# An early second query pair, and 16 warming products of 8 columns in place of 9 of 128, in a two-block transformer kernel

**Profiler page.** The page is one execution under the profiler, slowest core; times in us unless marked ns, Lnnn a source line. Parts: engine busy times, 40 slices in busy tenths (PEclk is TensorE's granted clock), DMA queues, the critical chain, the costliest instruction groups (busy, mean ns, idle before and its releaser), DMA issues.

```text
span 323.9 us, 5472 instructions; the slowest of 8 cores (322.6 to 323.9 us)
## 1 busy us (share of the span) xinstructions
PE 313.5 (97%) x2005; PEld 279.4 (86%) x2005; DVE 228.5 (71%) x406; ACT 217.8 (67%) x374; POOL 149.7 (46%) x110
## 2 busy tenths in 40 slices
PE   6899999999999999999999999999999989999996
PEld 5787899989989989888779999998988879899995
DVE  3697668655653654959688888898998556966754
ACT  3596776675676675668768687787776666856541
POOL 2426783295298395470634362543315443253410
PEclk9999999999999999999999999999999999999999
DMA  4923327736527636160230412203200523575701
GB/s 99 267 76 111 131 68 194 211 117 191 179 85 194 164 103 198 66 177 20 68 130 2 130 67 66 100 33 130 67 0 6 161 95 98 168 238 165 238 8 65
DMA packets 11312, 37.92 MB, mean 117 GB/s; under 512 B 1531, under 2 KB 1787, under 8 KB 11286
## 3 DMA queue, kind: packets, MB, share of 16 engines
q1 hardware_dynamic: 11142, 37.32, 37.8%
q10 hardware_dynamic: 144, 0.26, 0.2%
HBM read 37.05 MB, written 0.52 MB: 116 GB/s over the span
## 4 chain that ended last, share of the span: by engine, by line
PE 81%; DVE 6%; ACT 4%; DMA 3%; issue 2%; POOL 2%; SPq 0%; ACTq 0%
PE PS L138 20%; PE PS L139 19%; PE PS L140 19%; PE PS L370 12%; PE PS L1258 4%; PE PS L416 2%; DVE XN L991 2%; PE PS L1177 2%; DMA RAW<-ctx_t 2%; DMA RAW<-wkv 1%; POOL W_lo L287 1%; ACT W_hi L282 1%; ACT PS L730 1%; DVE NMAX L974 1%; PE PS L1237 1%
## 5 line engine op out<-in xcount | busy, mean ns | idle before, releaser
L287 POOL TENSOR_TENSOR W_lo<-RAW,W_hi 128x1024 fp32r<-128x1024 f32 x38 | 92.4, 2437 | 84.8 <-ACT W_hi L282 83.4
L282 ACT ACTIVATE W_hi<-RAW 128x1024 fp32r<-128x1024 f32 x68 | 71.4, 1056 | 15.4 <-PE PS L140 7.8
L138 PE MATMUL PS<-XTh,W_hi 128*128 128x256 f32 x200 | 56.9, 285 | 0.1
L140 PE MATMUL PS<-XTh,W_lo 128*128 128x256 f32 x200 | 56.6, 283 | 0.0
L139 PE MATMUL PS<-XTl,W_hi 128*128 128x256 f32 x200 | 56.6, 283 | 0.0
L287 DVE TENSOR_TENSOR W_lo<-RAW,W_hi 128x1024 fp32r<-128x1024 f32 x30 | 40.2, 1346 | 15.9 <-ACT W_hi L282 15.4
L138 PEld LDWEIGHTS PS<-XTh,W_hi 128*128 128x128 f32 x200 | 38.3, 192 | 1.1 <-DVE XTl L355 0.5
L139 PEld LDWEIGHTS PS<-XTl,W_hi 128*128 128x128 f32 x200 | 38.3, 192 | 0.6
L140 PEld LDWEIGHTS PS<-XTh,W_lo 128*128 128x128 f32 x200 | 38.3, 192 | 0.0
L370 PE MATMUL PS<-W_hi,CTX_OR_PROBS 128*128 128x512 f32 x128 | 34.9, 396 | 0.0
L730 ACT ACTIVATE PS<-PS,NB,RQ 128x512 f32<-128x512 f32 x32 | 24.0, 749 | 12.6 <-DVE NB L980 12.6
(11 more groups left out here) (170 smaller groups left out, 750.5 us busy)
## 6 DMA issues: line engine op xcount, KB each, us to landing
RAW<-wb SPq DMA_DIRECT2D x24, 512.0 KB, 4.0
RAW<-wd SPq DMA_DIRECT2D x20, 512.0 KB, 3.8
RAW<-wc SPq DMA_DIRECT2D x16, 512.0 KB, 3.8
RAW<-wkv SPq DMA_DIRECT2D x8, 512.0 KB, 4.9
X<-x SPq DMA_DIRECT2D x2, 256.0 KB, 6.0
RAW<-wa SPq DMA_DIRECT2D x1, 256.0 KB, 3.6
RAW<-ctx_t ACTq DMA_DIRECT2D x1, 256.0 KB, 4.0
RAW<-ctx_t SPq DMA_DIRECT2D x1, 256.0 KB, 5.4
```

What stands on the lines that cost most here:

```text
L138: nc.tensor.matmul(out, a_hi, b_hi, start=first, stop=False)
L140: return nc.tensor.matmul(out, a_lo, b_hi, start=False, stop=last)
L282: nc.scalar.activation(W_hi[:, i % RING, :], RAW[:, slot, :], ACT.Copy).then_inc(w_hi, 1)
L287: ops.tensor_tensor(W_lo[:, i % RING, :], RAW[:, raw_of(i)[0], :], f32(W_hi[:, i % RING, :]), ALU.subtract).then_inc(w_lo[LO_ON_VECTOR[i]], 1)
```

**Starting point.**

| | us |
|---|---|
| median of 3 runs | 326.58 |
| lowest, highest | 325.04, 356.86 |
| profiled execution, its own time | 325.62 |
| its span (slowest core; cores 322.6 to 323.9) | 323.9 |
| TensorE busy | 313.5 (97%) |
| VectorE, ScalarE, GpSimd busy | 228.5, 217.8, 149.7 |

**Reference program.**

```python
x = x + tanh(g_xattn[0]) * L0_xattn(layernorm(x), ctx)   # softmax((ctx Wq + bq)(ctx Wk + bk)^T), 512 x 512, applied to x
x = x + tanh(g_ffn[0])   * L0_ffn(layernorm(x))          # silu(gate) * up, then down; inner width 2048
x = x + tanh(g_xattn[1]) * L1_xattn(layernorm(x), ctx)   # 16 heads of 128, rms-normed queries and keys, Wo
x = x + tanh(g_ffn[1])   * L1_ffn(layernorm(x))          # gates: top 2 of 8 experts, plus a shared expert; exact gelu
```

**Change tried.** The warming call makes 16 products whose held side has 8 columns of the identity and whose result has 8 rows; 128 columns are still streamed. The second query pair is projected entirely before the head loop, its second tile into another bank, and the last value block moves behind the transposes of that pair, with its context rows copied beforehand into a tile of their own. The output product of a head waits for the head's high part, and for its low part only ahead of its third product. The two parts of the gate weights lie side by side, so that two products of 16 columns take the place of three of 8; their sum is taken where the logits are copied. In the last layer norm, adding EPS moves from GpSimd to VectorE. Splitting the second biases (B2) moves from head 8 into the expert groups 2 and 3.

```diff
 NCOL = COL_B1 + EXPERT_GROUPS * IC
 RAW_SLOTS, RING = 3, 4
-WARM_UP, KEEP_WARM = 9, (7, 1)
+WARM_UP, KEEP_WARM = 16, (7, 1)
...
 FIRST_RELEASES = {h: [("Wq", h // 2 + 1)] for h in range(1, 12, 2)}
 SECOND_RELEASES = {h: [("Wo", h // 2 - 1)] for h in range(3, 10, 2)}
-FIRST_RELEASES[14] = [("Wo", 4), ("Wq", 7)]
+FIRST_RELEASES[14], SECOND_RELEASES[14] = [("Wo", 4)], [("Wq", 7)]
 SECOND_RELEASES[15] = [("Wo", 5)]
...
         IDENT = sb("IDENT", [P, P])
         COLS = sb("COLS", [P, NCOL])
         GATE_RAW = sb("GATE_RAW", [P, DC, E])
+        with nc.sbuf_tensor("LAST_ROWS", [P, 2, CC, P], F32R) as LAST_ROWS:
+            pass
         B2_RAW = sb("B2_RAW", [B2_ROWS, D])
         TRI = sb("TRI", [P, E, E])
         TG = sb("TG", [P, 4])
...
             nc.vector.bn_aggr(MV[:, t, :], ST[:, t, :]).then_inc(ln_mv, 1)
         def ln_rsqrt(pool, k, t):
-            pool.wait_ge(ln_mv, T * k + t + 1)
-            nc.gpsimd.tensor_scalar(VE[:, t:t + 1], MV[:, t, 1:2], EPS, None, ALU.add).then_inc(ln_ve, 1)
+            if k < 3:
+                pool.wait_ge(ln_mv, T * k + t + 1)
+                nc.gpsimd.tensor_scalar(VE[:, t:t + 1], MV[:, t, 1:2], EPS, None, ALU.add).then_inc(ln_ve, 1)
             pool.wait_ge(ln_ve, T * k + t + 1)
             nc.gpsimd.tensor_tensor(RSTD[:, t:t + 1], VE[:, t:t + 1], NHALF[:, 0:1], ALU.pow).then_inc(ln_rstd, 1)
...
                     pe.wait_ge(w_hi, TILE_AT[(kind, q)] + 1)
                 x, w = ((CTh, wh), (CTl, wh), (CTh, wl))[k]
                 for c in range(CC):
-                    last = nc.tensor.matmul(PS[:, KV_BANK[kv_at(task)], :], x[:, c, rows], w[:, c * 512:(c + 1) * 512],
+                    stationary = LAST_ROWS[:, k % 2, c, :] if task == GAP_FILL[7] else x[:, c, rows]
+                    last = nc.tensor.matmul(PS[:, KV_BANK[kv_at(task)], :], stationary, w[:, c * 512:(c + 1) * 512],
                                             start=c == 0 and k == 0, stop=c == CC - 1 and k == 2)
             return last
...
             kind, q, t = task
             n = kv_at(task)
             bank = KV_BANK[n]
+            if task == GAP_FILL[7]:
+                pe.wait_ge(last_rows, 1)
             if task in (("V", 0, 2), ("V", 0, 3)):
...
         EH = [[KT[:, 2048 * s + 512 * k:2048 * s + 512 * (k + 1)].rearrange("p (i n) -> p i n", i=IC) for k in range(2)]
               for s in range(2)]
-        GWh, GWl = (KT[:, 4096 + 32 * k:4096 + 32 * (k + 1)].rearrange("p (c e) -> p c e", c=DC) for k in range(2))
+        GW = KT[:, 4096:4096 + DC * 2 * E].rearrange("p (c e) -> p c e", c=DC)
+        GWh, GWl = GW[:, :, 0:E], GW[:, :, E:2 * E]
         B2, GT = KT[0:B2_ROWS, 5120:5632], KT[0:B2_ROWS, 6144:6144 + N]
         B2_LO, GT_LO = slice(32, 32 + E + 1), slice(64, 64 + E + 1)
...
         GATE_BANK, UP_BANK = [6, 4], [7, 5]
         Q_BANK, O_BANK, S_BANK, T_BANK = 2, 3, 4, 6
         LG_BANK, GT_BANK, E1_BANK, E2_BANK = 0, 1, [2, 3], [4, 6]
+        def query_bank(p, t):
+            return O_BANK if (p, t) == (1, 1) else Q_BANK
         E32 = [PS[:, bank, :] for bank in E1_BANK]
...
                     sp.dma_start(RAW[:, raw_of(i)[0], :], tile_source(tile)).then_inc(raw_ld[raw_of(i)[0]], 16)
                     if tile == ("Wq", 0):
                         sp.dma_start(GATE_RAW[:, :, :], gate_in).then_inc(gate_ld, 16)
+                    if tile == ("Wo", 2):
                         sp.wait_ge(b2_zero, 1)
                         for k in range(3):
                             sp.dma_start(B2_RAW[32 * k:32 * k + E + 1, :], b2_in).then_inc(gate_ld, 16)
...
                         k_scale(pool, *which)
                     elif kind == "split":
                         if which[0] == ("d", SWIGLU_GROUPS - 2):
+                            nc.gpsimd.tensor_copy(LAST_ROWS[:, :, :, :], CP.rearrange("p k (c n) -> p k c n", c=CC)[:, :, :, 3 * P:S]).then_inc(
+                                last_rows, 1)
                             for t in range(T):
                                 ln_rsqrt(pool, 2, t)
                             pool.wait_ge(ln_xn, T * 3)
                 tile_after(("V", 2))
                 query_rms(0)
                 tile_after(("Wq", 0))
+                pool.wait_ge(kv_mm, kv_at(GAP_FILL[7]) + 1)
+                nc.gpsimd.memset(B2_RAW[:, :], 0.0).then_inc(b2_zero, 1)
+                query_rms(1)
                 tile_after(("V", 3))
                 for h in range(H):
-                    if h % 2 and h + 1 < H:
+                    if h > 1 and h % 2 and h + 1 < H:
                         query_rms((h + 1) // 2)
                     for tile in FIRST_RELEASES.get(h, []) + SECOND_RELEASES.get(h, []):
                         tile_after(tile)
...
                     if p:
                         act.wait_ge(qt_mm, p)
                     pair = slice(t * 2 * HD, (t + 1) * 2 * HD)
-                    nc.scalar.activation(Q32[:, pair], PS[:, Q_BANK, pair], ACT.Copy).then_inc(q_cp, 1)
+                    nc.scalar.activation(Q32[:, pair], PS[:, query_bank(p, t), pair], ACT.Copy).then_inc(q_cp, 1)
                 def square_queries(p, t):
                     act.wait_ge(q_cp, T * p + t + 1)
...
                 kv_scalar(act, GAP_FILL[6])
                 exps(0, 0)
                 exps(0, 1)
-                kv_scalar(act, GAP_FILL[7])
                 copy_queries(1, 0)
                 square_queries(1, 0)
+                copy_queries(1, 1)
                 for h in range(H):
                     if h:
                         head_hi(h - 1)
                     if h + 1 < H:
                         exps(h + 1, 1)
                     if h == 0:
-                        copy_queries(1, 1)
+                        split_queries(1)
                         square_queries(1, 1)
+                        kv_scalar(act, GAP_FILL[7])
                     if h + QUERY_LEAD < H and h % 2:
                         copy_queries((h + QUERY_LEAD) // 2, 0)
                         square_queries((h + QUERY_LEAD) // 2, 0)
                     for tile in SECOND_RELEASES.get(h, []):
                         tile_after(act, tile)
-                    if h % 2 == 0 and h + 2 < H:
+                    if h and h % 2 == 0 and h + 2 < H:
                         split_queries(h // 2 + 1)
                     if h == 0:
                         tile_after(act, ("V", 3))
...
                     expert_hi(g)
                     if g == 0:
                         act.wait_ge(lgt_mm, 1)
-                        nc.scalar.activation(LGT, PS[0:E, GT_BANK, 0:N], ACT.Copy).then_inc(lgt, 1)
+                        nc.scalar.activation(LGT, PS[0:2 * E, GT_BANK, 0:N], ACT.Copy).then_inc(lgt, 1)
                     tile_after(act, ("w1", g))
                     if g == 1:
                         act.wait_ge(lg, 1)
                         nc.scalar.activation(LOG, LOG, ACT.Exp).then_inc(gate_exp, 1)
+                    if g == 2:
+                        nc.scalar.activation(B2, B2_RAW[:, :], ACT.Copy).then_inc(b2_hi, 1)
                     if g == 3:
                         act.wait_ge(gt_mm, 1)
                         nc.scalar.activation(GT, PS[0:B2_ROWS, GT_BANK, 0:N], ACT.Copy).then_inc(gt_hi, 1)
...
                     maximum(0, t)
                 normalise(0)
                 kv_vector(dve, GAP_FILL[6])
-                kv_vector(dve, GAP_FILL[7])
                 query_sums(1, 0)
                 for h in range(H):
                     if h:
                         head_lo(h - 1)
+                    if h == 1:
+                        kv_vector(dve, GAP_FILL[7])
                     probs_lo(h, 0)
-                    if h == 0:
-                        probs_lo(0, 1)
                     if h + 1 < H:
                         for t in range(T):
                             maximum(h + 1, t)
-                    if h:
-                        probs_lo(h, 1)
+                    probs_lo(h, 1)
                     if h + 1 < H:
                         normalise(h + 1)
+                    if h == 0:
+                        queries_lo(1)
                     if h + QUERY_LEAD < H:
                         query_sums((h + QUERY_LEAD) // 2, (h + 1) % 2)
-                    if h % 2 == 0 and h + 2 < H:
+                    if h and h % 2 == 0 and h + 2 < H:
                         queries_lo(h // 2 + 1)
                     if h == 8:
                         dve.wait_ge(gate_hi, 1)
                         nc.vector.tensor_tensor(GWl, GATE_RAW[:, :, :], f32(GWh), ALU.subtract).then_inc(gate_lo, 1)
-                        dve.wait_ge(b2_hi, 1)
-                        nc.vector.tensor_tensor(B2[B2_LO], B2_RAW[B2_LO, :], f32(B2[B2_LO]), ALU.subtract).then_inc(b2_lo, 1)
                 head_lo(H - 1)
...
                     residual(t, wo_mm, wo_count(H - 1, t), 2, c_acc)
                     dve.wait_ge(c_acc, t + 1)
                     ln_stats(dve, 3, t)
+                    dve.wait_ge(ln_mv, T * 3 + t + 1)
```

(52 more changed lines are left out.)

**After the run.** Change in run time: -0.61%.

| | before | changed |
|---|---|---|
| median of 8 runs, us | 325.24 | 323.64 |
| lowest | 324.93 | 322.73 |
| profiled execution, its own time | 325.62 | 322.73 |
| its span; spans of the eight cores | 323.9; 322.6 to 323.9 | 321.0; 319.9 to 321.0 |

The ratio is 0.9939, with a 95% interval of 0.9917 to 0.9960: some 2.0 us less (325.24 x 0.0061), no change by the 2% line.

A forecast was written before the change was run, and what follows sets the result against it. TensorE, busy for 97% of the span, was taken as the bound. Gap 0.6 + output product 0.4 + logits 0.5 - normalisation 0.1 = 1.4 us off 325.6, about 324.3, with scatter 324.6 us; range 322.8 to 328.0.

The forecast's parts named there:

- The gap: Query gap: early second pair fills the wait before the first transposes, and VectorE releases the next scores sooner; 0.6 us gained.
- the last value block behind the second pair's transposes: Query gap: the last value block, standing behind the second pair's transposes, removes their 0.4 us wait.
- The start: Kernel start: sixteen warming products end the projection some 0.2 us later, swallowed by a later wait; net nothing.
- the first 18 of the 32 warming instructions: Kernel start: these end at about 5.6 us as before; if the clock then rises, the other 14 end at 7.3.
- The narrow held side: Warming products at the start: still 128 columns streamed, only the held side narrower; expected to save nothing.
- The wait of 0.40 us for a weight's low part: Wait for W_lo at 14.81 us: swallows the projection's delay of some 0.2 us.
- The strongest way to the other side: Start: narrow products do not raise the clock; 328, up to 332 us; slower by over 2% given 0.04.
- The output product: End of attention: its first two products fill the 0.33 us wait for the low half; residual about 0.4 us earlier.
- The logits: Gate logits: 8 of 24 products, 0.06 us apart, are dropped; 0.5 us gained.
- the normalisation step on VectorE: One small normalisation step moved to VectorE: gives back 0.1 us.

**Why the prediction was right in its total, and which steps were not.**

The forecast was 324.6 us, in a range of 322.8 to 328.0, no change by 2%; measured were 323.64 us, 0.9939 of the kernel before. The main cause is the query gap, the stretch in which TensorE had waited for the second query pair: it is 2.1 us shorter on every profiled core (23.2 us against 25.3), partly offset at the start. With the gap alone put back as before, the changed kernel took 325.4 and 327.3 us at the full clock beside 325.6 of the kernel before, and the median span of its cores at the full clock ("the usual core" below) was 322.8 us, against 320.45 in the changed kernel and 323.0 before.

- **The gap, forecast 0.6 us, was 2.1: the mis-sized term.** The forecast looked only at what TensorE would do between its waits: the last value block behind the second pair's transposes, which fills the 0.4 us for the copied queries. That half was there and worth 1.1 us, not 0.6, since the other waits of the stretch shrank with it: with both halves in place TensorE's waits went from 1.7 us to 0.2. The other half the forecast missed. The diff moves one 1.02 us power of GpSimd from behind a 2.42 us weight split to in front of it, so that the norms of the second pair are out at 159.4 and not at 162.0 us. With only that instruction put back the changed kernel took 0.94 us longer in the same runs, and with only that instruction moved the kernel before took 1.2 us less (1.4 on the usual core). It stood in the trace of before as a 1.5 us wait of VectorE that named no releaser.
- **The start, forecast at nothing, cost 0.5 us on the slowest core and 0.67 on the mean of eight** (first layer norm's transposes at 23.36 before, 24.03 changed). The forecast let the clock rise after the first 18 of the 32 warming instructions and ended them at 7.3 us; that is the step that failed. From start to start an instruction took 0.213 us at 1.2 GHz and 0.109 at 2.4. On core 5 some 26 were slow and on core 1 some 17, and the warming ended at 7.96 and at 7.0 us. The narrow held side saved nothing, as forecast. The wait of 0.40 us for a weight's low part was absorbed, also as forecast. The Trainium skill, page "TensorE: Matmul & The Clock Gate", section "Wait — 56ns, not 53.3ns?", gives 106.7 ns from start to start for 128 columns at 1.2 GHz and 55.6 ns at 2.4; each instruction here, two of which make one float32 product, takes twice that at both levels (0.213 and 0.109 us), so the trace agrees in the ratio. The same page of the Trainium skill, section "What's actually happening", says that the number of slow products varies from run to run. The traces agree: on core 0 the clock rose at 6.8 us in one execution of the changed kernel and at 4.8 in another, and within one execution it is 26 instructions on one core and 17 on another.
- **With the old 9 products put back alone** the kernel took 322.60 us, 0.9903 of the kernel before, where the changed one is at 0.9939; the usual core was 1.0 us faster (median span 319.4 against 320.45), and one profiled core of eight was slower than any core of the changed kernel, as it ran 13 of the 18 products of its projection at the low clock (4.96 us for them). The longer warming costs the usual core and saves the unlucky one. Which of the two wins in the time of the slowest of eight is not settled: the intervals overlap.
- **The strongest way to the other side did not come**: products that hold 8 columns did raise the clock. Whether they raise it any differently from products that hold 128 was not tried.
- **The output product, forecast 0.4 us, was 0.46** from the product ahead of it to the residual (254.12 to 256.28 before, 252.11 to 253.81 changed). A further 0.27 us came between the eighth pair's transposes and that product (17.92 us before, 17.65 changed), probably from a line the forecast left out: one of two weight roundings of head 14 on ScalarE moved behind its exponentials. Before, the chain there ran through both (2.01 us of ScalarE from 245.80); changed, it stays on TensorE. This was read from the two traces, not run alone.
- **Left out as well: 0.36 us around heads 8 and 9**, where the second biases were split on ScalarE and VectorE. Before, the chain left TensorE from 209.69 to 219.12 us there; now it stays on it, and the stretch from the fifth pair's transposes to the seventh's is 25.6 us on every profiled core, against 26.0 before. That the moved split is the cause is likely, but was not run alone.
- **The logits, forecast 0.5 us, were 0.49; the normalisation step on VectorE, forecast at a loss of 0.1, was 0.10** (first residual to first expert product: 5.80 us before, 5.90 changed). Both right.
- **The total came out right by luck, as misses of both signs fell together.** (The sum has a slip as well: 325.6 less 1.4 is 324.2, not 324.3.) The slowest cores of the profiled executions differ by 2.9 us, twice the 1.4 forecast, the usual cores by 2.5, the timed runs by 2.0. What the timed runs lack beside the usual core is in part a loss that came with the change. Of the changed kernel's seven undisturbed runs three took 324.1 to 324.4 us, the others 322.7 to 323.2, and in each of the three one or more cores spanned 322.1 us or longer at a mean clock of 0.995. A profiled core of the changed kernel with its gap put back, which has the same last layer norm, shows where (windows; the columns are the stretch, its length, busy time of PE, PEld, DVE, ACT and POOL, then the granted clock, DMA share and GB/s):

```profile
260.00:262.00 2.00, 1.11 (x8) 0.89 (x8) 1.18 (x6) 1.20 (x2) 0.56 (x1) 1.00 0.09 35
262.00:264.00 2.00, 1.76 (x10) 1.47 (x9) 2.00 (x5) 1.65 (x3) 0.03 (x1) 0.74 0.00 0
264.00:266.00 2.00, 2.00 (x12) 2.00 (x11) 0.54 (x1) 0.00 (x0) 2.00 (x1) 0.50 0.00 0
266.00:268.00 2.00, 2.00 (x24) 1.98 (x24) 0.00 (x0) 0.55 (x2) 0.77 (x1) 0.91 0.74 260
```

TensorE is busy for 1.11 of 2 us while the layer norm is made, then it runs at the 1.2 GHz level for 3.4 us. Cores 0, 1 and 2 of that execution show it, the other five do not; three of its eight rows of spans:

```profile
core 0: 325.5 us, clock 0.995
core 1: 323.1 us, clock 0.995
core 3: 322.8 us, clock 1.000
```

On the cores 0 to 2 the stretch from the first residual after attention to the last took 66.1 us, on the other five 64.6: the fall costs 1.5 us. (Core 0 had lost another 1.2 us near 77 us.) That the changed kernel's cores at 0.995 lost their clock at this place is likely, but no trace of one is kept. A mean clock of 0.995 stands at 16 of the changed kernel's 114 cores that did not have the lowered clock, and at none of the 222 of the kernel before. It remained with the gap, the GpSimd power or the warming put back (7 of 46, 1 of 30 and 5 of 72 cores), so none of these three brings it alone. What is left of the change is the output product that waits less, the logits, the step of the last layer norm that moved to VectorE and the second biases. Which of these brings it was not tried. The kernel before has a tail of another kind: 13 of its 222 cores span 324.7 to 325.4 us at the full clock. No trace shows why.

**What to carry to other kernels.**

When a diff reorders the work of a bottleneck engine, go through the in-order programs of the helper engines too: a small instruction on a loaded helper (1 us of GpSimd) can stand behind a large one (2.4 us) that nobody needs yet, and putting it first won here as much as the whole reordering of TensorE (1.0 and 1.1 us). A wait whose releaser the profile can't name is worth tracing back to what ends when the wait does. Warming products in front of the first real one belong in the sum by time on each core, not by count, and the time of a kernel on eight cores is that of the core with the worst clock.

**What the runs showed of the hardware that was not expected.**

- The rise of the clock at the start differs by core within one execution: the time from start to start halves at 5.2 us on one core and at 7.1 on another, after the same products begun at 1.68 us. With a gap of 0.96 us between the warming and the projection one core stayed at the low level until 11.04 us.
- In the last layer norm, with TensorE busy for 1.11 of 2 us, the clock fell on some cores (granted 0.74, then 0.50, then back) and not on others that ran the same program. On all four profiled cores where it fell, it did so 6.0 to 6.1 us after the first residual.
- The lowered clock (0.81 until 169 to 176 us) always struck neighbouring cores together, 0 with 1, 2 with 3 and so on: in each of the 57 runs, of 96, that had it, in many of them on two of a die's four cores only.
- It went with a kernel through a whole group of runs more than with the chip: in two groups the changed kernel had it in all six runs and the kernel before in none of eleven on the same chip; in another the kernel before had it in ten of eleven. The runs do not show what decides it.
